# A graph kernel's edge loops: order of the two copies of a body, a separate shorter last step, and table entries read before the last body

## What was changed

VectorE and TensorE put the copy of the steps without further rounds right behind the branch and the other one after it, and the jump over the latter is announced at the body's start by a branch hint. All engines but GpSimd start their loops at body 0; for that, several semaphores are given a head start of 2, and VectorE adds one window of zeros ahead of step 0 of each layer. The last step of a layer has two tiles instead of four on all engines, and for that GpSimd's body 48 stands outside its loop. The entries that the last addition needs are read before body 48.

```diff
+U_LAST = -(-E // P) - U * (NS - 1)
+AHEAD = 2
+def tiles_in(last, q):
+    return U_LAST if last and q == 3 else U
...
         @block.sync
-                    sp.wait_ge(s_gath[2 * half], 64 * B)
-                    sp.wait_ge(s_gath[2 * half + 1], 64 * B)
+                    for q in (2 * half, 2 * half + 1):
+                        sp.wait_ge(s_gath[q], gathered(l, b - 1, q))
+                        sp.sem_inc(s_free, 1)
...
         @block.gpsimd
-            def gather_body(l, b, first):
+            def gather_body(l, b, first, last):
...
-                    for u in range(U):
+                    for u in range(tiles_in(last, q)):
                         k = (q % 2) * U + u
                         pool.indirect_dma_start(...)
...
-                gather_body(l, 0, l == 0)
-                with pool.Fori(1, NB) as b:
-                    gather_body(l, b, False)
+                gather_body(l, 0, l == 0, False)
+                with pool.Fori(1, NB - 1) as b:
+                    gather_body(l, b, False, False)
+                gather_body(l, NB - 1, False, True)
...
         @block.scalar
-                edge_body(l, 0, False)
-                with act.Fori(1, NB - 1) as b:
+                with act.Fori(0, NB - 1) as b:
                     edge_body(l, b, False)
                 edge_body(l, NB - 1, True)
...
         @block.vector
+            vec.sem_inc(s_hT, AHEAD)
+            vec.sem_inc(s_wfree, AHEAD)
+            vec.sem_inc(s_acc, AHEAD - 1)
...
-            def add_further(l, s, k, base):
-
-                T = NS * l + s
-                v0, v1 = extra_before(s), extra_before(s + 1)
+            def add_further(l, s, k, base, n=U):
+
+                further_of(l, s, k, base, n, extra_before(s), extra_before(s + 1))
+
+            def further_of(l, s, k, base, n, v0, v1):
+
                 with vec.If(v1 > v0):
...
-                with vec.If(after > before):
-                    edge_steps(l, b, first, last, base, True)
-                with vec.Else():
-                    edge_steps(l, b, first, last, base, False)
+                name = f"vector_{l}_{int(last)}"
+
+                vec.br_cond(after > before, name + "_further", name + "_plain")
+                with nc.body(name + "_plain", valid_engines=[vec.engine]):
+                    told = vec.mark_branch_hint_location()
+                    edge_steps(l, b, last, base, False)
+                    vec.br(name + "_end").branch_hint(told)
+                with nc.body(name + "_further", valid_engines=[vec.engine]):
+                    edge_steps(l, b, last, base, True)
+                    vec.br(name + "_end")
+                nc.switch_bb(name + "_end")
...
+                vec.memset(s_ps(1), 0.0).then_inc(s_acc, 1)
                 hidden(l, T, 0)
...
-                edge_body(l, 0, True, False)
-                with vec.Fori(1, NB - 1) as b:
-                    edge_body(l, b, False, False)
-                edge_body(l, NB - 1, False, True)
-                base = row_of(NB)[0]
+                with vec.Fori(0, NB - 1) as b:
+                    edge_body(l, b, False)
+
+                base = vec.value_load(body_row[0:1, 8 * NB:8 * NB + 1], min_val=0, max_val=N - 1)
+                v0, v1 = extra_before(NS - 1), extra_before(NS)
+                edge_body(l, NB - 1, True)
                 add_up(l, NS - 1, 1, base)
-                add_further(l, NS - 1, 1, base)
-                vec.wait_ge(s_acc, NS * (l + 1))
+                further_of(l, NS - 1, 1, base, U_LAST, v0, v1)
+                vec.wait_ge(s_acc, adds(l, NS - 1) + 1 + AHEAD)
                 vec.sem_inc(s_agg, 1)
...
         @block.tensor
-            def sums(k, onehot, width):
+            def sums(k, onehot, width, n):
 
                 for c in range(4):
-                    for u in range(U):
+                    for u in range(n):
                         ins = pe.matmul(s_ps(k)[:, c, 0:width], msg[:, k, u, c, :], onehot[:, u, :],
-                                        start=(u == 0), stop=(u == U - 1))
+                                        start=(u == 0), stop=(u == n - 1))
...
-                with pe.If(after > before):
+                name = f"tensor_{l}_{int(last)}"
+
+                pe.br_cond(after > before, name + "_further", name + "_plain")
+                with nc.body(name + "_plain", valid_engines=[pe.engine]):
+                    told = pe.mark_branch_hint_location()
+                    edge_steps(l, b, last, False)
+                    pe.br(name + "_end").branch_hint(told)
+                with nc.body(name + "_further", valid_engines=[pe.engine]):
                     edge_steps(l, b, last, True)
-                with pe.Else():
-                    edge_steps(l, b, last, False)
+                    pe.br(name + "_end")
+                nc.switch_bb(name + "_end")
...
-                edge_body(l, 0, False)
-                with pe.Fori(1, NB - 1) as b:
+                with pe.Fori(0, NB - 1) as b:
                     edge_body(l, b, False)
                 edge_body(l, NB - 1, True)
```

## The computation

```python
h = silu(edge_scalars @ Wfc1 / sqrt(FC_IN))            # per edge, 64 wide
w = h @ Wfc2 / sqrt(FC_H)                              # per edge, 192 wide: w0, w1, w2, w3
f0, f1 = x0 @ Wl1_0 ..., einsum(x1, Wl1_1) ...         # per node: the table to gather from
e0, e1 = f0[edge_src], f1[edge_src]                    # gather, per edge
mid0 = w0 * e0 * sh0                                   # messages, 384 wide in all
mid1 = w3 * einsum('eum,em->eu', e1, sh1) / sqrt(3.0)
mid2 = w1[:, :, None] * e0[:, :, None] * sh1[:, None, :]
mid3 = w2[:, :, None] * e1 * sh0[:, :, None]
n0..n3 = segment_mean(mid0..mid3, edge_dst)            # sum over the edges of each target
x = layernorm(x + self_connection + alpha * conv(n0..n3))
```

## Where the time went without the edit

| | |
|---|---|
| time, median of 3 runs (lowest to highest) | 2115.59 us (2110.64 to 2119.02) |
| the profiled execution | 2112.79 us, span 2111.0 us |
| TensorE (PE) busy | 1896.0 us (90%) |
| VectorE (DVE) busy | 1674.1 us (79%) |
| GpSimd (POOL) busy | 1510.4 us (72%) |
| ScalarE (ACT) busy | 1485.7 us (70%) |
| TensorE's mean granted clock | 0.974 of full speed |

### One profiled run, no edit

One profiled execution on the slowest core, in us unless ns is written; L12 is line 12 of the kernel. 1 busy time (PEld: TensorE's weight loads), 2 busy tenths in 40 slices (PEclk: granted clock), 3 DMA queues, 4 the chain that ended last, 5 costly groups with the idle time before them and its releaser, 6 DMA issues.

```text
span 2111.0 us, 56977 instructions
## 1 busy us (share of the span) xinstructions
PE 1896.0 (90%) x17405; PEld 1604.9 (76%) x17406; DVE 1674.1 (79%) x4479; ACT 1485.7 (70%) x5256; POOL 1510.4 (72%) x1593
## 2 busy tenths in 40 slices
PE   8999889899898898988999998988988999899886
PEld 6787777777787777777877877777777777777776
DVE  6888888888888888888658888888878888888876
ACT  4777777777777777776567777777777777777765
POOL 4777777777777777777257777777777777777771
PEclk8999999999999999999989999999999999999999
DMA  6333333333333333333123333333333333333331
GB/s 188 75 75 73 74 74 75 73 74 76 74 74 74 75 74 74 74 74 74 23 74 76 74 75 73 74 76 74 73 74 76 74 73 75 74 74 74 75 70 39
DMA packets 162775, 158.02 MB, mean 75 GB/s; under 512 B 85715, under 2 KB 136328, under 8 KB 162730
## 3 DMA queue, kind: packets, MB, share of 16 engines
q0 software_dynamic: 75264, 128.55, 25.4%
q1 hardware_dynamic: 83930, 26.36, 5.3%
q10 hardware_dynamic: 3536, 2.52, 0.5%
HBM read 151.19 MB, written 6.10 MB: 75 GB/s over the span
## 4 chain that ended last, share of the span: by engine, by line
DVE 22%; issue 21%; POOL 19%; DMA 16%; PE 16%; ACT 3%; DVEq 2%; POOLq 1%; SPq 0%; ACTq 0%
POOL e_src L385 19%; DMA e_src<-ftab,idx 16%; PE PS L948 9%; DVE msg L735 3%; DVE hot L637 3%; DVE t L708 3%; PE PS L940 3%; DVE p L732 2%; DVE msg L742 2%; PE PS L931 2%; DVE hT L692 2%; ACT e_sh L430 1%; DVE msg L734 1%; DVE msg L739 1%; DVE acc L634 1%
## 5 line engine op out<-in xcount | busy, mean ns | idle before, releaser
L385 POOL DMA_INDIRECT e_src<-ftab,idx x1568 | 1482.6, 946 | 510.3 <-issue 469.1
L948 PEld LDWEIGHTS PS<-hot,msg 128*97 128x97 f32 x12544 | 1136.8, 169 | 295.9 <-issue 190.8
L948 PE MATMUL PS<-hot,msg 128*97 128x97 f32 x12544 | 1196.6, 254 | 153.0 <-ACT msg L437 80.9
L437 ACT ACTIVATE msg<-p,sh 128x64 f32<-128x64 f32 x3136 | 790.6, 335 | 402.0 <-DVE p L732 401.8
L430 ACT ACTIVATE e_sh<-e_src,sh 128x160 f32<-128x160 f32 x1568 | 539.8, 416 | 7.1 <-DMA e_src<-ftab,idx 2.4
L700 DVE TENSOR_TENSOR em<-e_src,PS 128x384 f32<-128x384 f32 x392 | 216.9, 553 | 274.0 <-DMA e_src<-ftab,idx 272.8
L940 PE MATMUL PS<-w_sb,hT 64*128 64x192 f32 x3136 | 369.2, 353 | 36.0 <-DVE hT L692 21.6
L940 PEld LDWEIGHTS PS<-w_sb,hT 64*128 64x128 f32 x3136 | 252.8, 188 | 81.2 <-DVE hT L692 37.1
L931 PE MATMUL PS<-es,w_sb 32*128 32x256 f32 x784 | 276.8, 433 | 3.8 <-DVE XY L599 3.3
L414 ACT ACTIVATE sig<-PS 128x256 f32<-128x256 f32 x392 | 145.2, 370 | 143.7 <-PE PS L931 143.6
L708 DVE TENSOR_REDUCE t<-em 128x128 f32<-128x384 f32 x392 | 229.7, 586 | 0.0
(11 more groups left out here) (109 smaller groups left out, 407.5 us busy)
## 6 DMA issues: line engine op xcount, KB each, us to landing
e_src<-ftab,idx POOLq DMA_INDIRECT x1568
es<-es_t SPq DMA_DIRECT2D x196, 64.0 KB
idx<-src_t SPq DMA_DIRECT2D x196, 4.0 KB
sh<-sh_t SPq DMA_DIRECT2D x196, 16.0 KB
ftab<-FT ACTq DMA_DIRECT2D x6, 320.0 KB, 5.1
XY<-x_nodes SPq DMA_DIRECT2D x6, 320.0 KB, 7.6
ftab<-FT SPq DMA_DIRECT2D x6, 320.0 KB, 2.5
nodes_out<-XY SPq DMA_DIRECT2D x5, 320.0 KB
```

The lines of the kernel that those rows point to most:

```text
L385: pool.indirect_dma_start(out=e_src[:, q, u, :], out_offset=None, in_=ftab, in_offset=bass.IndirectOffsetOnAxis(ap=idx[:, half, k:k + 1], ...
L437: ins = act.activation(msg[:, k, u, 1 + m, 0:S0], p1[:, k, u, :], ACT.Copy, scale=sh[:, half, k * U + u, 1 + m:2 + m])
L948: ins = pe.matmul(s_ps(k)[:, c, 0:width], msg[:, k, u, c, :], onehot[:, u, :], start=(u == 0), stop=(u == U - 1))
```

## Expected

GpSimd's gathers were taken to pace both edge loops, with gains only at each layer's end: 5.5 us per layer, between 4 and 7, two layers 11 us. 2115.6 - 11 = 2104.5 us, between 2099 and 2111.5.

## Measured

Run time went down by 0.61%.

The changed kernel takes 2101.95 us (median of 6 runs, 2101.53 to 2107.45) against 2115.28 us before (6 runs, 2110.64 to 2121.48): a ratio of 0.9939, 95% interval 0.9928 to 0.9951, so 12.9 us faster by the ratio. The profiled execution took 2104.19 us, with a span of 2102.4 us.

A forecast was written before the change was run, and what follows sets the result against it.

The forecast's parts named there:

- GpSimd sets the pace, and a faster branch inside the loops counts for nothing: Both edge loops: GpSimd needs 5.0 us per four-tile step, the other engines about 4.4, so faster branches there gain nothing.
- Two gathers fewer, 2.5 us per layer, and 3 us of halved work: Last step of each layer: two tiles save 2.5 us of gathers and 3 us of other engines' work, not simply additive.
- TensorE's stop of 3.23 us at the entry of the last body: Entering each layer's last body, TensorE stands still 3.23 us behind the branch; the last sums start 2.7 us late.
- 5.5 us per layer: End of each layer: the gain taken, between near 4 us and 7 us; 11 us over two layers.
- 4 us (the engines stay late): End of each layer: if engines stay late, shorter gathers gain nothing; 3 + 0.8, near 4 us gained.
- 7 us (the stop goes): End of layer: if TensorE's entry stall goes, the end comes at 2062.1 instead of 2069.4, 7 us gained.
- 4.4 us for a step of the other engines: Edge loops: engines other than GpSimd need about 4.4 us per four-tile step and wait for gathered rows.
- The entries read ahead, 0.8 us per layer gained: Last addition to next product, 1.36 us, mostly table entries being read; reading them ahead saves about 0.8 us.
- The danger named, that entering its new last body stops GpSimd, near 2124 us: GpSimd's separate last body: a 3.23 us stop, TensorE's stall staying, other entry code: about 2124 us; chance of over 0.5% slower 0.03.

## Afterwards

### Why the prediction was right, and which of its steps were not

The forecast was 2104.5 us, 11 us less than before, between 2099 and 2111.5; measured were 2101.95 us, a ratio of 0.9939 (0.9928 to 0.9951), 12.9 to 13.3 us less. Number and direction held. Two of the steps behind it did not.

**The main cause.** The loops run at GpSimd's pace, 1.25 us a gather, before and after; the gain lies in the end of each of the two layers and the start of the node work behind it. Two parts bring about half of it each. The first is the last step of two tiles, 4.5 to 6 us: with that step alone back at four tiles the kernel took 2108.36 us (ratio 0.9969, interval 0.9957 to 0.9981, against 0.9939), and its trace was 4.55 us longer from the first gather on. The second is the steps lying right behind the branch with the announced jump, together with the entries read ahead: with all of these undone the kernel took 2109.24 us (ratio 0.9971, 0.9959 to 0.9982), 6.8 us more by the ratios.

Inside the second part no single edit is clear of the noise. With the order and the announcement undone the kernel took 2107.08 us (ratio 0.9950), with the announcement alone gone 2106.49 us (0.9949), about 2 us each by the ratios. The two layers' ends were then 27.9 and 25.9 us long in the traces, against 25.2 in the changed kernel. The mechanism, TensorE's stop, is shown; the size only roughly. The loops from body 0 and the head starts of the semaphores were not undone by themselves. They are in the kernel of 2109.24 us, which is 6.1 us faster than before, no more than the last step of two tiles is worth, so nothing is left that shows a gain by them.

**GpSimd sets the pace, and a faster branch inside the loops counts for nothing.** Right. A gather takes 946 ns and 0.30 us of issue in both kernels.

**Two gathers fewer, 2.5 us per layer, and 3 us of halved work, which do not simply add up.** Right. The gathers' stretches went from 979.04 and 978.77 to 976.63 and 976.53 us. ScalarE's last products went from 2.02 to 1.06 us and the last sums from 32 to 16 rows. Yet going back to four tiles moved layer two's node work by 2.58 us and not by 5.5. In layer one the other engines were late behind the gathers. In layer two of the kernel with four tiles they were not: VectorE waited 1.05 us for the last step's rows. But TensorE's sums in the last body took 2.96 us there, and 4.47 in the changed kernel at a lower clock, which took back what the halved work saved.

**TensorE's stop of 3.23 us at the entry of the last body, seen as what makes the last sums 2.7 us late.** Half right. The stop was the branch: it went with the new order and came back, 3.03 us, with the old one, and in the kernel before one transfer on the first instruction queue ran inside it. The Trainium skill, page "Runtime: NRT & Kernel Launch", section "Instruction fetch mechanics", says that code is prefetched purely sequentially, and that a taken branch to a target not yet loaded waits for a transfer. The traces agree: 27 transfers on that queue before, 16 after, 22 with the old order put back, 20 with the announcement alone gone. But the engines did not come on time. A stop of VectorE, 2.18 us, stood in the same place, and TensorE's first product of that body came only 1.1 us earlier in layer two, counted from the layer's first gather: (2047.78 - 1075.34) - (2043.32 - 1071.95). In layer one it was 1.3 us. The forecast had taken 5.5 us per layer as a middle between 4 us (the engines stay late) and 7 us (the stop goes), and it came near by luck in part. In the stretches that it was about, the gathers and the layers' ends, the changed kernel is 9.4 us shorter than the first trace of the kernel before and 10.5 us shorter than the second, of 11 forecast. What brings the medians to 13.3 us is node work, for which it had no term. Its 4.4 us for a step of the other engines stood on no row: behind the stop the sums of two steps followed each other by 3.8 us (2056.77 and 2060.54), so that part of a delay is made good.

**The entries read ahead, 0.8 us per layer gained.** This step failed. The hand-over did shrink, by 1.25 us (1.36 to 0.11). But the three register loads were moved to the entry of the last body, where VectorE stood still for them, 0.65 us each. With the entries read behind again, the stop shrank to 0.23 us and the time stayed: 2104.05 us, ratio 0.9936 against 0.9939. A load taken off one end of a critical stretch was put at its other end.

**What the forecast had no term for.** First, the exit of the last body. With the new order alone, without the announcement, TensorE stopped there (1.92 us, and 2.08 in layer one), and the order showed no gain. Second, TensorE's clock at the start of the node work. In layer two its fifty products took 5.85 us in one trace of the kernel before and 9.05 in another, with 2.05 us of idling ahead of both. In the three traces in which the idling was 0.8 us (the changed kernel, four tiles in the last step, the old order of the copies) they took 5.85 us each time. In the five in which it was 1.8 to 2.1 us they took 5.85, 7.47, 7.48, 9.05 and 9.10 us. In layer one the first 8 us of the node work had a granted clock of 1.00 in the same three, and of 0.79 in two of the five others. So a shorter hand-over seems to make the slow start rarer, which is worth up to 3.2 us, and this can be why the two kernels' medians are further apart (13.3 us) than their first traces (8.6 us). Eight traces say so; no timed run isolates it.

**The danger named, that entering its new last body stops GpSimd, near 2124 us.** It did not happen: the gathers of that body follow each other with the same 0.30 us between them.

### What to carry to other kernels

Where one engine paces a loop, look for the gain at the loop's end, and read there what the others are still waiting for. Where code is chosen by a branch, put the usual copy right behind it and announce the jump over the other one: here neither the order without the announcement nor reading ahead on top of it showed a gain, because a stop turned up at the other end of the same stretch. Before moving register loads off a critical stretch, check that the new place is off it too, with some slack: three loads are 2 us.

### What the runs showed of the hardware that was not expected

A single register load from SBUF on VectorE held it for about 0.65 us ((2.18 - 0.23) / 3), while the load of six registers at the start of a body in the loop stands in a gap of 0.70 us in all (ahead of 1961.37 us in the changed kernel).

TensorE's granted clock after the same 2.05 us of idling differs from run to run: 1.00 in one trace and 0.68 in the other over the first 10 us of layer two's node work, in the same kernel. 0.68 is a mean of the two levels, 1.2 and 2.4 GHz, over that stretch. The Trainium skill, page "TensorE: Matmul & The Clock Gate", section "What's actually happening", calls the number of slow matmuls at a kernel's start run-variable; these two traces show the like in the middle of a kernel, with 3.2 us between them.

GpSimd's gathers were slower by 2 ns of 946 in one trace, and the two stretches of gathers by 4.5 us together. With 1,564 of them in a row, that alone is a spread of 0.2% from run to run.
